# Edge-message layer on one core: picked rows made two batches ahead, 14 fewer gathers, and regrouped work at both ends

**Profile.** One profiled execution on the slowest core, in us unless ns is written; L12 is line 12 of the kernel. 1 busy time (PEld: TensorE's weight loads), 2 busy tenths in 40 slices (PEclk: granted clock), 3 DMA queues, 4 the chain that ended last, 5 costly groups with the idle time before them and its releaser, 6 DMA issues.

```text
span 501.1 us, 13385 instructions
## 1 busy us (share of the span) xinstructions
PE 454.2 (91%) x4713; PEld 383.4 (77%) x4713; DVE 381.8 (76%) x1289; ACT 298.8 (60%) x443; POOL 338.6 (68%) x336
## 2 busy tenths in 40 slices
PE   1617999999999999999999999999999999999753
PEld 0405888888888888888888888878878788878453
DVE  6604578888889887888788888778778678697665
ACT  4107666667676776667666666666666657555402
POOL 0477777777777777777777777777777777772000
PEclk9965899999999999999999999999999999999955
DMA  5366443343432434232323333233223322000000
GB/s 159 89 107 186 116 118 103 88 125 85 111 105 74 116 88 102 72 104 74 95 66 108 71 66 102 65 82 82 65 53 98 49 52 50 9 7 5 2 2 17
DMA packets 29694, 39.68 MB, mean 79 GB/s; under 512 B 8428, under 2 KB 15095, under 8 KB 29614
## 3 DMA queue, kind: packets, MB, share of 16 engines
q1 hardware_dynamic: 17632, 34.79, 24.1%
q0 software_dynamic: 10400, 2.68, 6.5%
q10 hardware_dynamic: 1582, 1.18, 0.9%
HBM read 37.93 MB, written 0.70 MB: 77 GB/s over the span
## 4 chain that ended last, share of the span: by engine, by line
PE 70%; DVE 13%; issue 6%; DMA 4%; SPq 2%; DVEq 2%; ACT 1%
PE picked L556 27%; PE sums L577 24%; PE hps L537 10%; PE zps L598 6%; DVE acc L852 5%; DVE mx L801 3%; DMA pix<-pick_table 3%; SPq L317 2%; DVE prod L828 1%; PE hps L694 1%; PE picked L694 1%; DVEq L844 1%; DVE hot L788 1%; DMA prod<-pick_src 1%; DMA pick_table<-src_hl 1%
## 5 line engine op out<-in xcount | busy, mean ns | idle before, releaser
L389 POOL DMA_INDIRECT mx<-x_table,src_sb x325 | 337.4, 1038 | 115.0 <-issue 98.1
L556 PE MATMUL picked<-pick_hi,hot 128*128 128x208 f16 x918 | 186.5, 257 | 14.5 <-DVE mx L801 10.7
L577 PE MATMUL sums<-prod,hid 128*65 128x80 f32 (+8 forms) x1568 | 191.1, 261 | 0.1
L556 PE MATMUL picked<-pick_lo,hot 128*128 128x208 f16 x918 | 185.6, 256 | 0.0
L801 DVE TENSOR_REDUCE mx<-picked 128x32 f32<-128x416 f32 (+1 forms) x241 | 135.8, 564 | 39.1 <-PE picked L556 38.3
L577 PEld LDWEIGHTS sums<-prod,hid 128*65 128x65 f32 x1568 | 160.2, 139 | 2.6 <-issue 0.9
L437 ACT ACTIVATE s_sb<-sums 65x480 f32<-65x480 f32 (+5 forms) x206 | 107.9, 533 | 89.3 <-PE sums L577 86.7
L852 DVE TENSOR_TENSOR acc<-z_sb,acc 128x4 f32 (+8 forms) x784 | 110.5, 166 | 28.8 <-DVE acc L852 15.3
L556 PEld LDWEIGHTS picked<-pick_hi,hot 128*128 128x128 f16 x918 | 91.1, 99 | 49.3 <-issue 33.7
L828 DVE TENSOR_TENSOR prod<-mx,within 128x512 f32<-128x512 f32 (+8 forms) x98 | 106.0, 1081 | 20.5 <-DMA mx<-x_table,src_sb 13.2
L556 PEld LDWEIGHTS picked<-pick_lo,hot 128*128 128x128 f16 x918 | 91.1, 99 | 2.5 <-issue 0.6
(11 more groups left out here) (89 smaller groups left out, 80.8 us busy)
## 6 DMA issues: line engine op xcount, KB each, us to landing
pix<-pick_table SPq DMA_DIRECT2D x20, 320.0 KB
pix<-pick_table SPq DMA_DIRECT2D x21, 288.0 KB
pix<-pick_table SPq DMA_DIRECT2D x20, 287.5 KB
pix<-pick_table SPq DMA_DIRECT2D x21, 258.8 KB
mx<-x_table,src_sb POOLq DMA_INDIRECT x325
ea<-edge_t SPq DMA_DIRECT2D x48, 66.0 KB
pix<-pick_table SPq DMA_DIRECT2D x6, 256.0 KB
pix<-pick_table SPq DMA_DIRECT2D x6, 230.0 KB
```

Of the source, the lines that this page charges most:

```text
L389: pool.indirect_dma_start(out=mx[:, n % MXB * TB + t, :], out_offset=None, in_=x_table, in_offset=bass.IndirectOffsetOnAxis(ap=src_sb[:, a ...
L556: last = nc.tensor.matmul(to, hot[n % HOTB][:, c, at:at + P], part[:, c, :, :], start=(c == 0 and part is pick_hi), stop=(c == 1 and part ...
L577: last = nc.tensor.matmul(sums[g % SUMB][0:HX, (t - first) * cols:(t - first + 1) * cols], hid[:, n % HB * TB + t, :], product(n)[:, t, :, ...
```

**Timings so far.**

- median of 3 runs: 505.31 us (502.49 to 505.33)
- the profiled execution: 502.94 us, its span 501.1 us, mean granted clock 0.952
- TensorE matmul: busy 454.2 us (91%)
- VectorE, ScalarE, GpSimd: busy 381.8, 298.8 and 338.6 us
- picks (`picked`), sums, hidden layer (`hps`), messages (`zps`) on TensorE: 1836, 1568, 392 and 800 matmul records
- folds (`acc`) on VectorE: 784, mean 166 ns
- granted clock in the last two of 40 slices: 0.5
- gathers on GpSimd: 325, mean 1038 ns, the first at 18.4 us and the last at 453.5 us

**Task.**

```python
h = relu(layernorm(x))                       # 3125 x 16
hid = silu(edge_attr @ W1 + b1)              # 100000 x 64
We = (hid @ W2 + b2).reshape(-1, 16, 16)
msg = einsum('ei,eio->eo', h[src], We)
aggr = segment_sum(msg, dst) / max(count, 1)
out = layernorm(aggr + h @ root + bias) * ln_w + ln_b
x + silu(out + h)
```

**Modification.**

- 14 tiles of the 325 are picked and no longer gathered (311 gathers).
- Picks, and their selection, are made two batches ahead of the sums in place of one; the picks of batch 1 therefore stand before the main loop, and the products of batch n+1 are made in slots 1 and 3 of batch n.
- The hidden layer of a batch is made in one place, by its four matmuls in a row in place of two and two, and ScalarE applies its function to 1024 columns at once in place of two times 512.
- At the start the first nodes of the tiles come to their place out of PSUM by ScalarE, and the totals by a small matmul, in place of three stores to HBM and three loads; only one store and load is left. The request for the indices of batch 1 follows another semaphore, that of batch 2 the second subtraction of `rel`. The store of the feature table goes from ScalarE's queue to SyncE's.
- The folds of batch 45 are done in the turns of the batches before the last one in place of the last.
- Matmuls whose result nobody reads are added: 6 after the first transposes, 11 after the last messages, and 11 more when 12 folds are left.

```diff
-PICKS_OF = {3: (11, 10), 4: (10, 10), 5: (10, 10), 6: (10, 9), 7: (10, 9), 8: (9, 9), 9: (9, 9), 10: (9, 8), 11: (8, 8)}
+PICKS_OF = {3: (11, 11), 4: (11, 10), 5: (10, 10), 6: (10, 10), 7: (10, 10), 8: (10, 9), 9: (9, 9), 10: (9, 8), 11: (8, 8)}
...
+EARLY = 6
+AHEAD = 2
+LAST = 11
...
-    return max(1, len(pick_banks(n + 1))) if n + 1 < NB else 2
+    return max(1, len(pick_banks(n + AHEAD))) if n + AHEAD < NB else 4
...
             for k in range(2):
                 sp.dma_start(pick_table[k, :, :].rearrange("n (j e) -> (n j) e", j=2),
                              src_hl[:, k, :]).then_inc(s_hilod, 16)
+            sp.wait_ge(s_xh, 1)
+            table = x_table.rearrange("(l h) c -> l h c", h=HIGHS)
+            sp.dma_start(table[0:LOW0, :, :], xh[0:LOW0, 0:HIGHS, :]).then_inc(s_table, 16)
+            sp.dma_start(table[LOW0:LOW, :, :], xh[:, HIGHS:WINS, :]).then_inc(s_table, 16)
             sp.wait_ge(s_hilod, 32)
             load_picks(0)
-            sp.wait_ge(s_spanw, 3)
-            sp.dma_start(node_table.rearrange("(r k) -> r k", k=HALF), span_node[:, :]).then_inc(s_spand, 16)
-            sp.dma_start(more_table.rearrange("(r k) -> r k", k=HALF), span_more[:, :]).then_inc(s_spand, 16)
-            sp.dma_start(total_table.rearrange("(r k) -> r k", k=1), span_total[:, :]).then_inc(s_spand, 16)
+            sp.wait_ge(s_row, 1)
             load_picks(1)
             load_features(1)
-            sp.wait_ge(s_spand, 48)
-            sp.dma_start(nodes[:, :], node_table.rearrange("(a k) -> a k", a=1)).then_inc(s_span, 16)
-            sp.dma_start(mores[:, :], more_table.rearrange("(a k) -> a k", a=1)).then_inc(s_span, 16)
-            sp.dma_start(totals[:, :], total_table.rearrange("(a k) -> a k", a=1)).then_inc(s_span, 16)
+            sp.wait_ge(s_rel, 2)
             load_picks(2)
             for c in range(2, EAB):
                 load_features(c)
+            sp.dma_start(more_table.rearrange("(r k) -> r k", k=HALF), span_more[:, :]).then_inc(s_spand, 16)
+            load_picks(PIXB)
+            sp.wait_ge(s_spand, 16)
+            sp.dma_start(mores[:, :], more_table.rearrange("(a k) -> a k", a=1)).then_inc(s_span, 16)
             for n in range(PIXB, NB):
-                load_picks(n)
+                if n > PIXB:
+                    load_picks(n)
                 if (n - PIXB) % (CHUNK * HALF // TB) == CHUNK * HALF // TB - 1:
...
             act.wait_ge(s_var, 1)
             nc.scalar.activation(stat[:, 1, :], stat[:, 0, :], ACT.Sqrt, scale=1.0 / C, bias=eps[:, :]).then_inc(s_sd, 1)
-            act.wait_ge(s_xh, 1)
-            table = x_table.rearrange("(l h) c -> l h c", h=HIGHS)
-            act.dma_start(table[0:LOW0, :, :], xh[0:LOW0, 0:HIGHS, :]).then_inc(s_table, 16)
-            act.dma_start(table[LOW0:LOW, :, :], xh[:, HIGHS:WINS, :]).then_inc(s_table, 16)
             act.wait_ge(s_warm, 1)
             nc.scalar.activation(warm[:, 0:1], one[:, :], ACT.Silu).then_inc(s_warm, 1)
-            def hidden(n, a):
-                act.wait_ge(s_hps, 2 * n + a + 1)
-                if n >= HB and a == 0:
+            def hidden(n):
+                act.wait_ge(s_hps, n + 1)
+                if n >= HB:
                     act.wait_ge(s_sum, SUM_AT[n - HB + 1])
                     act.wait_ge(s_further, (n - HB) // PER_ROUND + 1)
-                at = n % HB * TB + a * HALF
-                nc.scalar.activation(hid[:, at:at + HALF, 0:HID].rearrange("p (q t) k -> p q t k", q=2),
-                                     hps[:, :, 0:QUAD * HID].rearrange("p q (t k) -> p q t k", k=HID), ACT.Silu).then_inc(s_h, 1)
+                at = n % HB * TB
+                nc.scalar.activation(hid[:, at:at + TB, 0:HID], hps[:, :, :].rearrange("p q (t k) -> p (q t) k", k=HID),
+                                     ACT.Silu).then_inc(s_h, 1)
...
                                      scale=-1.0 / SCALE).then_inc(s_hots1, 1)
-            hidden(0, 0)
+            hidden(0)
+            act.dma_start(dst_sb[:, :], dst_edge).then_inc(s_dst, 16)
             act.wait_ge(s_xT, CH)
             full = WINS * C // P
             rest = WINS * C - full * P
             nc.scalar.activation(xT[:, 0:full, :], pT[:, 0:full * P].rearrange("p (k n) -> p k n", n=P), ACT.Copy)
             nc.scalar.activation(xT[0:rest, full, :], pT[0:rest, full * P:(full + 1) * P], ACT.Copy).then_inc(s_xTc, 1)
-            hidden(0, 1)
             act.dma_start(root_diag[:, :], root_rows).then_inc(s_rootd, 16)
-            act.dma_start(dst_sb[:, FIRST:NT], dst_edge[:, FIRST:NT]).then_inc(s_late, 16)
             act.wait_ge(s_small, 2)
-            hidden(1, 0)
+            hidden(1)
+            for k, part in enumerate((slice(0, FIRST), slice(FIRST, NT))):
+                act.wait_ge(s_rel, k + 1)
+                nc.scalar.activation(nodes[:, part], base[k][0:1, :], ACT.Copy).then_inc(s_nodes, 1)
             distances(1)
             hots(1)
-            hidden(1, 1)
             act.dma_start(w2_cols[:, :, :], w2_rows).then_inc(s_w2, 16)
             act.dma_start(row_params[:, :, :], rows).then_inc(s_par, 16)
             act.dma_start(close[:, :], close_rows).then_inc(s_par, 16)
...
                     if n + 2 < NB:
                         if j == 0:
-                            hidden(n + 2, 0)
+                            hidden(n + 2)
+                    if n == 0 and j == 2:
+                        act.wait_ge(s_total, 1)
+                        nc.scalar.activation(totals[:, :], zps[0:1, 0:NH], ACT.Copy).then_inc(s_totals, 1)
+                    if n + 3 < NB:
+                        if j == 0:
+                            distances(n + 3)
                         if j == 2:
-                            hidden(n + 2, 1)
-                    if n + 3 < NB:
-                        if j == 1:
-                            distances(n + 3)
-                        if j == 3:
                             hots(n + 3)
...
         def _(pe):
-            def hidden(n, a):
-                h = 2 * n + a
-                c = h // CHUNK
-                if h % CHUNK == 0:
+            def keep_warm(bank, times):
+
+                for _ in range(times):
+                    nc.tensor.matmul(bank[:, 0:P], ident[:, :], ident[:, :], start=True, stop=True)
+
+            def hidden(n):
+                per = CHUNK * HALF // TB
+                c = n // per
+                if n % per == 0:
                     pe.wait_ge(s_ea[c % EAB], 32 * (c // EAB + 1))
-                if h >= 1:
-
-                    pe.wait_ge(s_h, h)
-                for q in range(2):
-                    of = slice(q * ROWS, q * ROWS + EX)
-                    last = nc.tensor.matmul(hps[:, q, 0:QUAD * HID], ea[c % EAB][of, h % CHUNK, :], w1_diag[of, :],
-                                            start=True, stop=True)
+                if n >= 1:
+
+                    pe.wait_ge(s_h, n)
+                for a in range(TB // HALF):
+                    for q in range(2):
+                        of = slice(q * ROWS, q * ROWS + EX)
+                        last = nc.tensor.matmul(hps[:, q, a * QUAD * HID:(a + 1) * QUAD * HID],
+                                                ea[c % EAB][of, n % per * TB // HALF + a, :], w1_diag[of, :],
+                                                start=True, stop=True)
                 last.then_inc(s_hps, 1)
...
                 if t == 0:
-                    pe.wait_ge(s_h, 2 * n + 2)
+                    pe.wait_ge(s_h, n + 1)
                     pe.wait_ge(s_prod, 2 * n + 1)
                 if t == HALF:
                     pe.wait_ge(s_prod, 2 * n + 2)
                 if t == first and g < SUMB:
-                    pe.wait_ge(s_rel, 2 - g)
+                    pe.wait_ge(s_nodes, 2 - g)
                 if t == first and g >= SUMB:
...
                 nc.tensor.transpose(pT[0:cols, k * P:(k + 1) * P], flat[:, k * P:k * P + cols],
                                     ident[:, :]).then_inc(s_xT, 1)
-            hidden(0, 1)
+            keep_warm(sums[0], EARLY)
             pe.wait_ge(s_tables, 2)
             def root(k):
@@ -655,8 +668,10 @@
                     pe.wait_ge(s_diag, 1)
                     for k, of in enumerate((slice(0, FIRST), slice(FIRST, NT))):
                         nc.tensor.matmul(base[k], all_one[:, :], diag[:, of], start=True, stop=True).then_inc(s_base, 1)
-                if j in (2, 3):
-                    hidden(1, j - 2)
+                if j == 2:
+                    hidden(1)
+            for j in range(len(pick_banks(1))):
+                pick(1, j)
             pe.wait_ge(s_xTc, 1)
             pe.wait_ge(s_rootd, 16)
             for k in range(CH):
...
                 for j in range(slots_of(n)):
                     if n + 2 < NB:
                         if j == 0:
-                            hidden(n + 2, 0)
-                        if j == 2:
-                            hidden(n + 2, 1)
-                    if n + 1 < NB:
```

(82 more changed lines are left out.)

**Predicted.** The prediction took TensorE to bound the middle, and transfers and their order the start. Its terms were 505.3 + 5 - 8 - 9 - 5 - 3, about 485 us, stated as 486, range 477 to 497 us.

**After the run.** New time over old: 0.971, so faster.

| | before | after |
|---|---|---|
| median | 504.12 us (4 runs, 502.49 to 505.33) | 489.02 us (4 runs, 487.53 to 492.06) |
| ratio, 95% interval | | 0.971 (0.9651 to 0.9769) |
| span of the profiled execution | 501.1 us | 487.6 us |

A forecast was written before the change was run, and what follows sets the result against it.

The forecast's parts named there:

- removing gathers buys nothing by itself, since GpSimd is not what TensorE waits for: Middle of the kernel: TensorE, busy 49.74 of 50 us, does not wait for GpSimd, so fewer gathers alone gain nothing.
- The 14 picked tiles cost 5.0 us on TensorE: Middle: eight pick matmuls take 0.71 us, so the 56 for 14 more picked tiles add 5.0 us.
- One place for the hidden layer saves 8 us: Middle: one hidden place a batch in place of two saves 49 x 0.15 to 0.2, about 8 us.
- picks that take 0.11 us longer behind the hidden layer: Middle: picks after the hidden layer take 0.82 us, others 0.71; one place fewer a batch saves that 0.11 us.
- The start gains 9 us: Start: without three stores and loads, requests reordered, transfers land 7 to 9 us earlier; batch 1's picks fill idle TensorE time.
- The closing matmuls gain 5 us: End: closing matmuls of 5.70 and 5.56 us run in about half if TensorE is kept busy; about 5 us is left.
- the folds and last picks 3: End: folds moved out of the last batch and last picks made a batch earlier give about 3 us.
- The rival, 0/1 columns that come late in each batch and cost 28 us: 46 batches: columns 0.6 us late cost 28 us, time near 515 us; slower by over 1% had chance 0.05.

**Why the total was right, and which steps were wrong.**

The main cause of the measured outcome: TensorE's own path became about 20 us shorter, to about 483 us, but GpSimd's gathers, which run beside it, now set the end, at 489.02 us; and they end that early only because there are 14 fewer of them. After the change they follow one another from 15.2 us to 448.4 us without a pause beyond 0.32 us, and 39.2 us of work follow the start of the last one. With the 325 gathers of before put back and everything else as changed, the last one started at 461.4 us and the kernel took 504.61 us, 1.0033 of before. With 14 gathers simply left out it took 483.03, and with the products altered so that they no longer hold the gathers up (one input, the one-hot left out), 482.44. The gathers therefore add about 5 to 6 us to TensorE's path. Fourteen fewer gathers without the rest of the change were not tried.

- **"removing gathers buys nothing by itself, since GpSimd is not what TensorE waits for", said of the middle: wrong for the kernel as changed, and the step that failed, since the sum then had no term for the gathers.** It fitted the kernel before, where TensorE's waits name no gather in the middle. But the gathers there took 436 us from first to last, and the last one started at 453.5 us, 19 us ahead of TensorE's last messages (472.7 us). With the 39.2 us of work that follow the last gather after the change, that gives a span of 492.7 us, 8.4 us under the 501.1 of before: an estimate of all that TensorE could gain before the gathers bind, where 20 us were forecast. The busy share of 68% hid it: between two gathers stands 0.3 us of issue (98.1 us in all), in which GpSimd is not free.
- **The 14 picked tiles cost 5.0 us on TensorE: near enough, as far as is known.** With the hidden layer in two places again, the middle was 4.0 us longer than before; the picks two batches ahead are in that difference too.
- **One place for the hidden layer saves 8 us: right that it saves, too small, and half of its working does not hold.** Split in two places again, it made the middle 12.7 us longer, 0.26 us a batch against the 0.15 to 0.2 forecast. Its matmuls were busy for 69.3 us so, and for 56.5 together, which is the whole gain. The other source, picks that take 0.11 us longer behind the hidden layer, is not there: in the kernel before, eight of them behind it took 0.89 us from the first start to the last end (440.22 to 441.11 us) and eight others 0.88 (442.03 to 442.91). With the picks, the middle became 8.7 us shorter (383.5 to 374.8), not 3.
- **The start gains 9 us, as the loop gets under way at 49.1 us and the picks of batch 1 fall into idle time: misread and mis-sized, 5.8 us to the first round of messages.** The loop began at 40.3 us before and at 38.1 after; at 49.1 us stood its third slot, which waited 3.5 us for ScalarE. And the picks of batch 1 do not come for nothing: with picks one batch ahead again the first messages came at 55.1 us, 10.4 us earlier than before the change, and in the five kernels with two ahead at 59.7 to 61.0 us. The very first picks came 4.1 us later after the change (21.9 against 17.8), as the indices of batch 0, asked for 1.2 us later, landed at 20.7 us and not at 16.6; in the new order the table's store goes ahead of them and the indices of batch 1 follow 4 us behind. That these share the transfers' time is argued, not tried. It did not set the first messages: in the other kernels with picks two ahead the first picks came at 20.1 to 20.4 us, and the messages no earlier (59.8 to 61.0). Part of the gain is clock: in the three stretches of 5 us from 40 to 55 us it was granted at 0.50, 0.50 and 0.63 before, and at 0.73, 0.92 and 1.00 after; what the 6 added matmuls have in that was not tried.
- **The closing matmuls gain 5 us and the folds and last picks 3: not there as measured.** From round 22 to the end it took 53.1 us after 52.1 before, because TensorE waited 4.5 us for products, and these for gathers. With 14 gathers left out the same stretch took 45.1, so 7.0 of the 8 us exist once the gathers are out of the way. The closing step itself missed: the second part took 5.56 us, not half, since the granted clock fell to 0.50 (1.2 GHz) at about 472 us; it did not wait for VectorE. The fall came though TensorE had worked from 466.4 us on with no pause over 0.24 us; it had stood still for 1.7 us before that.
- **The rival, 0/1 columns that come late in each batch and cost 28 us:** not seen; TensorE was busy for 50.00 of 50 us from 200 to 250 us.

The total came out because the misses cancel, and that is luck. Forecast were 9, 3 and 8 us for start, middle and end. TensorE's path gave 4.6, 8.7 and 7.0 with 14 gathers left out, 20.2 of span; with the gathers in the way it was 5.8, 8.7 and -1.0, 13.5 of span.

The half of the change that stands in its name, picks two batches ahead, took time. Put back to one batch, all else as changed, the kernel took 482.74 us (0.9602 of before, against 0.971). The gathers then were busy for 328.7 us in place of 339.7 and ended 10.7 us earlier. What lengthens them is in the main VectorE's products: over the trace after, 79 gathers start while a product runs, and they take 40.6 us more than 944 ns each; with picks one batch ahead these are 69 and 33.5 us, before the change 76 and 27.3. With products of one input 82 gathers start so, and they take no longer than 944 ns in the mean. The making of the 0/1 columns on VectorE (`hot`), which reads one tile and a column of marks, holds gathers up too: 42 of them by 4.2 us in all after the change, 28 by 1.0 with picks one ahead. Why both meet the gathers at a worse moment when picks run two ahead stays open; the place of the products in a batch changes along with the picks, and the two were not tried apart.

**What to carry to other kernels.**

Before a change that speeds up the limiting engine, look for the engine whose instructions follow one another without a real pause, even where its busy share is 70%: its last start plus the work that must follow it is a floor under the time that a gain on the limiting engine doesn't move, as long as that work stays (448.4 and 39.2 us here, a span of 487.6). Work that moves between two paths should be priced on both. And where GpSimd issues gathers all the time, what VectorE does meanwhile, two-input products above all, is part of the gathers' price.

**What the runs showed of the hardware.**

- A gather that starts while a VectorE product with two inputs from SBUF runs ends 0.82 us after the product's end, at up to 2.40 us in place of 0.94. With products of one input and equal length (1065 ns) the mean gather fell from 1092 to 957 ns. The Trainium skill, SBUF — State Buffer, section "Who interferes with whom", says that a VectorE instruction with two SBUF inputs contends with a GpSimd instruction that reads SBUF; the trace agrees for gathers that start under a product. In the other order it shows nothing: a gather that started 0.07 us ahead of a product kept its 0.94 us, and the product its 1.62.
- One input does not make every VectorE instruction harmless: under the making of the 0/1 columns (128x1408, fp16, from 84.18 to 84.76 us) a gather that started at 84.35 us took 1.23 us, and so ended 0.82 us after it too.
- The 392 fp32 matmul records of the hidden layer were busy for 56.5 us in groups of eight, between fp16 picks, and for 69.3 in groups of four.
